# Keys and values of twelve sequences of the second wide attention projected ahead, in the opening of the local layers

## The diff under test

For the first 12 sequences, the keys and values of L2x are projected inside L1f: two sequences before its first round and three, four and three in the first three rounds, where the spins were. ScalarE writes each sequence's masked key halves and its values into one of two staging halves in SBUF, and a DMA stores the 512 KB in DRAM. In L2x the twelve are loaded, straight into the tiles that the scores and the weighing read; TensorE projects their queries where it projected keys, and ScalarE copies those queries out in place of VectorE. Sequences 12 to 15 go the old way.

```diff
...
+GIVEN_GROUPS = (2, 3, 4, 3)
+GIVEN = sum(GIVEN_GROUPS)
...
+        self.dram = nc.dram_tensor(f"given_{name}", (GIVEN, P, 2, 512), F32).ap()
...
             def context_in(s):
-                after(sp, s_V, s.n - 1)
+                if s.n < G:
+                    return
+                after(sp, s_V, s.n - 1 - G)
                 sp.dma_start(cT[:, s.p], c.dram["ctxT"][s.n]).then_inc(s_ctx[s.p], 16)
+
+            def given_keys(s):
+                if s.n < G:
+                    if s.n < 2:
+                        sp.wait_ge(given.s_kept[s.p].sem, given.s_kept[s.p].seen + 16 * (G // 2))
+                    after(sp, s_S, 4 * s.n - 4)
+                    sp.dma_start(kEO[:, s.p].rearrange("p k e t -> p (k e t)"), given.dram[s.n, :, 0]).then_inc(s_kd[s.p].sem, 16)
+
+            def given_values(s):
+                if s.n < G:
+                    if s.n == 0:
+                        sp.wait_ge(s_zero, 2)
+                    after(sp, s_pv, 4 * s.n - 4)
+                    sp.dma_start(vx[:, s.p].rearrange("p h d -> p (h d)"), given.dram[s.n, :, 1]).then_inc(s_vd[s.p].sem, 16)
+
             def get(s):
                 if 3 <= s.n < 3 + SWIFT:
                     sp.wait_ge(s_sum0, TOPK * (s.n - 2))
@@ -578,7 +622,8 @@
             if store is not None:
                 c.dma(sp, "L3b", gbf[:, :], c.dram["row_L3f"].partition_broadcast(P))
...
             def keys(s):
-                pool.wait_ge(s_kc, s.n + 1)
+                if s.n < G:
+                    return
+                pool.wait_ge(s_kc, s.n + 1 - G)
                 for eo in range(2):
                     ins = nc.gpsimd.tensor_tensor(kEO[:, s.p, :, eo], kc[:, s.p],
                                                   c.parity[:, eo, :].unsqueeze(1).broadcast_to([P, KC, P]), ALU.mult)
...
-                pe.wait_ge(s_k, s.n + 1)
+                if s.n < G:
+                    pe.wait_ge(s_kd[s.p].sem, s_kd[s.p].seen + 16 * s.h + 16)
+                else:
+                    pe.wait_ge(s_k, s.n + 1 - G)
...
-                pe.wait_ge(s_ctx[s.p], s.h * 16 + 16)
+                if s.n < G:
+                    if s.n < 2:
+                        spin(nc, c, psS[:, 3], 3)
+                    pe.wait_ge(s_hT, s.n + 1)
+                    project(wq, hT, s, s_Q)
+                    return
+                pe.wait_ge(s_ctx[s.p], (s.h - G // 2) * 16 + 16)
                 if s.n < 2:
                     spin(nc, c, psS[:, 3], 3 if s.n or store is None else 1)
                 pe.wait_ge(s_hT, s.n + 1)
@@ -745,10 +801,14 @@
             def queries(s):
                 if s.n < 2:
                     spin(nc, c, psS[:, 3], 3)
-                pe.wait_ge(s_kc, s.n + 1)
+                if s.n < G:
+                    return
+                pe.wait_ge(s_kc, s.n + 1 - G)
                 project(wq, hT, s, s_Q)
 
             def values_in(s):
+                if s.n < G:
+                    return
...
-                act.wait_ge(s_K, s.n + 1)
-                after(act, s_k, s.n - 1)
+                if s.n < G:
+                    act.wait_ge(s_Q, s.n + 1)
+                    after(act, s_S, s.n * 4 - 4)
+                    for k in range(KC):
+                        ins = nc.scalar.activation(qT[:, s.p, k], psA[:, k * P:(k + 1) * P], ACT.Identity, scale=DH ** -0.5,
+                                                   bias=bq4[:, k:k + 1])
+                    ins.then_inc(s_q, 1)
+                    return
+                act.wait_ge(s_K, s.n + 1 - G)
+                after(act, s_k, s.n - 1 - G)
                 for k in range(KC):
                     ins = nc.scalar.activation(kc[:, s.p, k], psA[:, k * P:(k + 1) * P], ACT.Identity, bias=bk[:, k:k + 1])
                 ins.then_inc(s_kc, 1)
...
+            def context_in(j):
+                if j > 1:
+                    sp.wait_ge(s_kv.sem, s_kv.seen + j - 1)
+                sp.dma_start(cT[:, j % 2], c.dram["ctxT"][j]).then_inc(s_ctx[j % 2].sem, 16)
+
+            def keep(j):
+                sp.wait_ge(s_ek.sem, s_ek.seen + BLANK + j + 1)
+                sp.dma_start(given.dram[j], stage[:, j % 2]).then_inc(given.s_kept[j % 2].sem, 16)
+            context_in(0)
+            context_in(1)
+            for j in range(GIVEN):
+                if j == starts[3]:
+                    shift(Step(0, 0, 0))
+                if j + 2 < GIVEN:
+                    context_in(j + 2)
+                keep(j)
             rounds([(weights_in, 0)])
-            rounds([(shift, -2)])
+            for n in range(1, N):
+                shift(Step(n, n % 2, n // 2))
 
         @block.gpsimd
         def _(pool):
@@ -1626,6 +1729,21 @@
...
+            c.wait(pe, "L2x")
+
+            def context_product(j):
+                bank = psB if j % 2 else psA
+                pe.wait_ge(s_ctx[j % 2].sem, s_ctx[j % 2].seen + 16 * (j // 2) + 16)
+                pe.wait_ge(s_ek.sem, s_ek.seen + BLANK + max(j - 1, 0))
+                for o in range(KC):
+                    for k in range(KC):
+                        nc.tensor.matmul(bank[:, o * P:(o + 1) * P], wk[:, k, o * P:(o + 1) * P], cT[:, j % 2, k],
+                                         start=(k == 0), stop=(k == KC - 1))
+                for k in range(KC):
+                    mm = nc.tensor.matmul(bank[:, D:2 * D], cT[:, j % 2, k], wv[:, k], start=(k == 0), stop=(k == KC - 1))
+                mm.then_inc(s_kv.sem, 1)
+            for j in group(0):
+                context_product(j)
             c.wait(pe, "L1f0")
...
             def values_in(s):
                 after(pe, s_vx, s.n)
+                if s.n < len(GIVEN_GROUPS):
+                    pe.wait_ge(s_ek.sem, s_ek.seen + BLANK + starts[s.n + 1])
                 product(psA[:, :], s, 2, s_v)
 
             def output(s):
                 pe.wait_ge(s_oT, s.n + 1)
                 after(pe, s_x, s.n)
                 after(pe, s_done, s.n - 1)
+                if s.n < 2:
+                    pe.wait_ge(s_ek.sem, s_ek.seen + BLANK + starts[s.n + 3])
                 for k in range(4):
                     mm = nc.tensor.matmul(psB[:, D:2 * D], oT[:, k], part(s, WQKV + k * D, D), start=(k == 0), stop=(k == 3),
...
             def turn(s):
+                if s.n < 3:
+                    pe.wait_ge(s_vx, s.n + 1)
+                    after(pe, s_x, s.n - 1)
+                    for j in group(s.n + 1):
+                        context_product(j)
                 after(pe, s_oT, s.n - 1)
                 after(pe, s_xT, s.n - 2)
                 pe.wait_ge(s_hT, min(s.n + 2, N))
-                if s.n < len(FILL):
-                    spin(nc, c, psP[:, 0], FILL[s.n])
                 for w in range(2):
...
+            c.wait(act, "L2x")
+            for k in range(KC):
+                for e in range(2):
+                    nc.scalar.activation(bkp[:, k, e:e + 1], c.parity[:, e, 0:1], ACT.Copy, scale=bk[:, k:k + 1]).then_inc(s_ek.sem, 1)
+            act.wait_ge(s_ek.sem, s_ek.seen + BLANK)
+
+            def context_copy(j):
+                bank, i = psB if j % 2 else psA, j % 2
+                act.wait_ge(s_kv.sem, s_kv.seen + j + 1)
+                if j > 1:
+                    act.wait_ge(given.s_kept[i].sem, given.s_kept[i].seen + 16 * (j // 2))
+                spread = kept_k[:, i].rearrange("p (k e t) -> p k e t", k=KC, e=2)
+                for k in range(KC):
+                    for e in range(2):
+                        nc.scalar.activation(spread[:, k, e], bank[:, k * P:(k + 1) * P], ACT.Identity, scale=c.parity[:, e, 0:1],
+                                             bias=bkp[:, k, e:e + 1])
+                nc.scalar.activation(kept_v[:, i].rearrange("p (h d) -> p h d", h=H16)[:, :, 0:DH],
+                                     bank[:, D:2 * D].rearrange("p (h d) -> p h d", h=H16), ACT.Copy).then_inc(s_ek.sem, 1)
+
+            def context_copies(s):
+                if s.n < 3:
+                    for j in group(s.n + 1):
+                        context_copy(j)
+            for j in group(0):
+                context_copy(j)
             c.wait(act, "L1f0")
             act.wait_ge(s_one, 4)
 
@@ -1828,7 +1983,7 @@
...
-                    (rows, 1), (gelu_table, -3), (at(gates, 0), -3), (at(gates, 1), -3), (at(gates, 2), -3), (turned, 0)])
+                    (rows, 1), (gelu_table, -3), (at(gates, 0), -3), (at(gates, 1), -3), (at(gates, 2), -3), (context_copies, 0), (turned, 0)])
```

More of the change, by code:

```diff
@@ L266, in wait, with __init__ @@
         eng.wait_ge(self.loaded[name], 16 * n)
+GIVEN_GROUPS = (2, 3, 4, 3)
+GIVEN = sum(GIVEN_GROUPS)
+SPENT = ((("L0x", 32), ("L1x", 48)), (("L0f", 128), ("const", 48)), (("x0", 16), ("x1", 16)), (("x2", 16), ("x3", 16)))
+assert GIVEN % 2 == 0
+class Counted:
+    def __init__(self, sem, seen):
+        self.sem, self.seen = sem, seen
+class Given:
+    def __init__(self, nc, name, loaded, products, copies):
+        self.dram = nc.dram_tensor(f"given_{name}", (GIVEN, P, 2, 512), F32).ap()
```

(48 more changed lines are left out.)

## The program it belongs to

```python
x = x + jnp.tanh(g_ffn[1]) * _L1_ffn_ref(_layernorm(x, axis=-1), ...)      # local layers: 2 layers of windowed attention and MLP
x = x + jnp.tanh(g_xattn[2]) * _L2_xattn_ref(_layernorm(x, axis=-1), ctx_1024, W_kv, W_q, W_proj, b_proj)

def _L2_xattn_ref(x, mem, W_kv, W_q, W_proj, b_proj):
    kv = (mem @ W_kv).reshape(B, Nkv, 2, HEADS, HEAD_DIM)      # 16 heads of 16
    k = kv[:, :, 0].transpose(0, 2, 1, 3)
    v = kv[:, :, 1].transpose(0, 2, 1, 3)
    q = (x @ W_q).reshape(B, Nq, HEADS, HEAD_DIM).transpose(0, 2, 1, 3)
    attn = jnp.einsum('bhqd,bhkd->bhqk', q, k) * SCALE
    attn = jax.nn.softmax(attn, axis=-1)
    out = jnp.einsum('bhqk,bhkd->bhqd', attn, v)
    return out.transpose(0, 2, 1, 3).reshape(B, Nq, C) @ W_proj + b_proj
```

## Baseline

| | before |
|---|---|
| median of 3 runs | 1715.99 us |
| profiled execution, its own time | 1720.75 us |
| its span | 1718.9 us |
| TensorE (matmul) busy | 1632.8 us, 95% |
| VectorE busy | 1181.4 us, 69% |
| ScalarE busy | 965.4 us, 56% |
| GpSimd busy | 930.3 us, 54% |
| mean granted TensorE clock | 0.993 of full |

### One profiled run, no edit

How to read it: one execution, slowest core, us unless ns; L and a number is a source line. 1 busy time by engine, 2 the same in 40 slices (tenths; PEclk the granted TensorE clock), 3 DMA queues, 4 the chain that set the end, 5 groups by cost and what they waited for, 6 DMA issues and landing times. The chain is left out here.

```text
span 1718.9 us, 38864 instructions
## 1 busy us (share of the span) xinstructions
PE 1632.8 (95%) x12068; PEld 1296.1 (75%) x12068; DVE 1181.4 (69%) x3494; ACT 965.4 (56%) x2713; POOL 930.3 (54%) x1247
## 2 busy tenths in 40 slices
PE   6999799979889999999999999989998999999998
PEld 4787578858646777777777777768886888977886
DVE  4787766627657777777777777547887476647875
ACT  3777445537535566665666665547773244437775
POOL 2356676558556555555555555333677244457762
PEclk9999999999999999999999999999999999999999
DMA  4333186556020000000000000012344445542200
GB/s 131 108 113 121 72 253 209 176 206 203 21 109 4 5 5 4 4 5 6 5 4 4 5 6 5 6 50 81 128 164 149 124 135 153 149 139 78 74 27 26
DMA packets 79672, 140.31 MB, mean 82 GB/s; under 512 B 11728, under 2 KB 61104, under 8 KB 77296
## 3 DMA queue, kind: packets, MB, share of 16 engines
q1 hardware_dynamic: 65744, 98.22, 18.6%
q0 software_dynamic: 13728, 39.60, 6.2%
HBM read 84.88 MB, written 50.82 MB: 79 GB/s over the span
## 5 line engine op out<-in xcount | busy, mean ns | idle before, releaser
L1730 PE MATMUL L1f_psQ<-L1f_xT,arena 128*128 128x128 f32 x1408 | 174.0, 277 | 0.9 <-ACT L1f_xT L1804 0.9
L1730 PEld LDWEIGHTS L1f_psQ<-L1f_xT,arena 128*128 128x128 f32 x1408 | 171.1, 194 | 4.4 <-ACT L1f_xT L1804 1.1
L1604 POOL TENSOR_TENSOR L1f_pr<-L1f_pr,L1f_rs 128x512 f32<-128x512 f32 x64 | 66.6, 1040 | 172.8 <-DVE L1f_rs L1906 118.0
L1822 ACT ACTIVATE L1f_sg<-L1f_psQ,vec1f 128x128 f32<-128x128 f32 x192 | 63.4, 364 | 132.3 <-PE L1f_psQ L1730 128.5
L2131 POOL DMA_INDIRECT outs_L2f<-L2f_tiles_ys,L2f_tiles_spot x79 | 76.4, 968 | 105.3 <-DVE L2f_tiles_spot L2415 88.7
L1658 PE MATMUL L1f_psQ<-arena,L1f_hT 128*128 128x512 f32 x256 | 118.4, 606 | 0.6 <-ACT L1f_hT L1811 0.6
L1614 POOL TENSOR_TENSOR L1f_rot<-L1f_qn,L1f_sinT 128x256 f32<-128x256 f32 x128 | 117.8, 951 | 0.0
L1597 POOL TENSOR_TENSOR L1f_rn<-L1f_ss,L1f_root_c 128x8 f32<-128x8 f32 x64 | 105.1, 1644 | 17.3 <-DVE L1f_ss L1896 14.1
L2131 POOL DMA_INDIRECT outs_L0f<-L0f_tiles_ys,L0f_tiles_spot x79 | 75.8, 959 | 42.3 <-ACT L0f_tiles_ys L2290 34.2
L1773 ACT ACTIVATE L1f_pr<-L1f_psS,L1f_mx 128x128 f32<-128x128 f32 x256 | 72.9, 372 | 41.1 <-DVE L1f_mx L1869 41.1
L1945 DVE SCALAR_TENSOR_TENSOR L1f_hid<-L1f_psQ,vec1f,L1f_sg 128x128 f32<-128x128 f32 x192 | 60.7, 343 | 51.0 <-ACT L1f_sg L1822 50.9
(11 more groups left out here) (531 smaller groups left out, 4645.7 us busy)
## 6 DMA issues: line engine op xcount, KB each, us to landing
L0f_tiles_xs<-rows_L0f SPq DMA_DIRECT2D x79, 144.0 KB
L2f_tiles_xs<-rows_L2f SPq DMA_DIRECT2D x79, 144.0 KB, 2.4
arena<-in_w_L2f SPq DMA_DIRECT2D x8, 1120.0 KB, 5.8
arena<-in_w_L1f SPq DMA_DIRECT2D x8, 1088.0 KB, 7.3
L1x_got<-outs_L0f SPq DMA_DIRECT2D x16, 512.0 KB, 4.2
L3x_got<-outs_L2f SPq DMA_DIRECT2D x16, 512.0 KB, 3.3
arena<-in_w_L0f SPq DMA_DIRECT2D x8, 768.0 KB, 4.6
rows_L0f<-zero SPq DMA_DIRECT2D x31, 144.0 KB
```

What stands on the lines that cost most here:

```text
L1604: nc.gpsimd.tensor_tensor(a, a, rs[:, s.p, 4 * r:4 * r + 4].unsqueeze(2).broadcast_to([P, 4, P]), ALU.mult).then_inc(s_scaled, 1)
L1730: mm = nc.tensor.matmul(out, w, xT[:, k], start=(k == 0), stop=(k == KC - 1), skip_group_check=True)
```

## A guess before measuring

Bound in the attention by a loop of ScalarE's exponentials and TensorE's turns, projection, scores and logits, in the local layers' opening by a serial chain; 20 us saved against 18.5 paid, 1715.99 - 1.5 = about 1714.5 us, range 1706 to 1723.

## Measured

About level: a run takes 0.28% more time than it did.

The kernel became slower, by little: 1721.62 us (median of 12 runs, 1718.19 to 1723.01) against 1715.67 us (13 runs, 1712.89 to 1720.46), ratio 1.0028 with a 95% interval of 1.0019 to 1.0037. In a second comparison on another occasion the same two kernels stood at 1719.38 and 1716.13 us, ratio 1.0016 (1.0005 to 1.0027).

The account below looks back on a forecast made before the run.

Parts of the forecast that it names:

- 20 us saved in the attention: Second wide attention: ten rounds give 16 us and the two opening sequences about 4 more, 20 us removed.
- 18.5 paid in the local layers: Opening of the local layers: delays of about 3, 4.5 and 6.5 us in three rounds, plus 4.5 ahead of them.
- leaning to faster: Whole kernel: faster by over 0.2% had chance 0.44, within 0.2% 0.26, slower by over 0.2% 0.30; sign weakly held.
- 1.6 us saved in each of ten rounds of the attention: Attention's steady rounds: TensorE saves 2.1 us, ScalarE's leg shrinks about 0.5, taken as 1.6 a round, 16 us in ten.
- ScalarE's part to shrink by 0.5 us: Loop of the attention's steady round: ScalarE loses its value copy, so its leg shrinks by only about 0.5 us.
- The opening: Start of the second wide attention: its two opening sequences lose links of a serial chain, about 4 us saved.
- strongest way to a slower kernel: Slower store and attention rounds held at 1.3 us saved by VectorE or load waits: about 1721 us; slower overall 0.30.
- That rival's other half: Local layers' opening: the store is slower than the load of that size, costing 1 us more for each group.
- The first two sequences, ahead of the first round: Start of the local layers: two sequences stand ahead of the first turned row and cost 4.5 us.
- the third: Third round of the local layers: products wait for the row sum written at 520.43, a delay of about 6.5 us.
- nothing gives this back: Local layers' opening: a round's chain is serial there, so none of the delays, 18.5 us in all, is recovered.
- the store that holds a staging half: Local layers' first two rounds: a 512 KB store holds a half 3.3 to 4 us; delays about 3 and 4.5.

## Afterwards

### Why the prediction was wrong

The prediction weighed 20 us saved in the attention against 18.5 paid in the local layers and gave 1714.5 us, leaning to faster. Both mechanisms were there and both terms were too large: 14.1 us were saved and 16.3 paid. The gain was too large by 5.9 us and the cost by 2.2, and that turned the sign.

**The main cause of the outcome.** Moving twelve projections out of the attention costs more in the local layers' opening than it saves in the attention. With the twelve projections made, copied and stored in the local layers and the attention left as it was, the kernel took 17.5 us more than the kernel before (ratio 1.0102). With the attention's half alone, which loaded zeros and ones in place of the twelve sequences' keys and values, it took 13.0 us less (0.9924). In the traces of the whole change the two phases are 16.3 us longer and 14.1 us shorter. With eight sequences instead of twelve it was 11.2 longer and 9.8 shorter, and the kernel was still slower (1.0012): at both sizes a sequence costs about 1.4 us and saves about 1.2. At eight, though, 2.4 of the 11.2 us stand in the one round behind the groups, 1.5 from a lower clock and 0.9 from a transfer that landed later.

**The failed step: 1.6 us saved in each of ten rounds of the attention.** A round closes on a loop: ScalarE's exponential blocks, then TensorE's last turns, projection, scores and logits. The prediction took ScalarE's part to shrink by 0.5 us, which leaves the whole query projection, 1.06 us, for TensorE's. The loop went from 9.90 to 8.66 us in the rounds compared. From the start of the last turns to ScalarE's copy of the logits it was 3.65 us (1238.68 to 1242.33) and is 2.75 (1212.02 to 1214.77): 0.90 us less, not 1.06, because the scores now start 1.02 us behind the turns where the projection had started 0.82 behind them. From the logits' copy to the next turns it was 6.25 and is 5.91, 0.34 less. The four blocks themselves moved together by the predicted 0.5 us (from the start of the first to that of the fourth 4.87 us, now 4.35), but the first of them now waits 0.24 us for VectorE's maximum. In the steady rounds that wait is there only twice; what holds the others back was not taken apart. Nine intervals between rounds became shorter, and not ten, by 1.18 us in the mean: 10.6 us where the prediction had 16. The opening gave 3.3 us (the prediction had 4). TensorE was idle for 0.10 us of the round compared before (9.80 us busy of 9.90) and is for 0.56 us now (8.10 of 8.66), so part of the work that it is spared turned into waiting. The prediction had named a round held at 1.3 us by VectorE, or by waits for the loads, as its strongest way to a slower kernel. The size came close to that; the trace shows the wait for VectorE and none for the loads. That rival's other half, a store slower than the 3.3 us of the load, did not come: the stores landed in 2.8 us.

**The cost of the local layers, term by term.** The first two sequences, ahead of the first round, cost 3.8 us (4.5 predicted). The first round was 2.3 us longer (3 predicted), the second 5.3 (4.5), the third 6.9 (6.5). The fourth was 2.0 us shorter, and this the prediction denied ("nothing gives this back"). Before, VectorE waits 3.02 us there for the DMA that shifts the row, and TensorE waits 1.61 us behind it. In the changed kernel that transfer passes while TensorE makes the third group's products. The sum is 16.3 us. That the single delays came out near is in part luck, since they were worked out from the store, which is no main cause (next paragraph), while 1.5 us of the second round's 5.3 came from the clock, which was left out.

**Why the opening was too narrow.** The prediction put the delays of the first two rounds on the store that holds a staging half. With the local layers' half alone and all stores and their waits left out, those rounds were 0.6 and 1.2 us shorter, 1.8 of some 7.6 us. The phase was no faster (679.9 beside 680.0 us), because the clock fell in the third round, which grew by 1.6 us. What fills the time is the projection itself: TensorE's products, 1.9 us from one sequence to the next, the load of the next context, which it awaited for 1.05 us in the second round and 1.50 in the third, then ScalarE's copies, and only then the turned queries. ScalarE took 1.76 us from one sequence's copies to the next, where the prediction had 1.6 (its own rule, five times 0.285, makes 1.43). Its four masked copies took 1.51 us, where four exponentials take 1.14. The page "ScalarE: Activation LUTs" of the Trainium skill, in its section "What ACT_TABLE_LOAD costs", states that each per-partition operand of an activation adds about 93 ns. These copies have two and the exponentials one; by that rule, an estimate from this page, four of them take 0.37 us more. The trace agrees (1.51 - 1.14 = 0.37).

**The clock, which the prediction left out.** Of the 5.3 us by which the second round grew about 1.5 came from TensorE's clock. Behind an idle time of 2.70 us the granted clock was 0.83 in the mean of 10 us, between full speed (2.4 GHz) and half of it, and the scores took 2.08 us instead of 1.16. With throwaway products in that gap, 11 before the scores, they were back at 1.16 us and the round 1.5 us shorter. The Trainium skill, page "TensorE: Matmul & The Clock Gate", section "HAM oscillation — how this bites in real kernels", describes waits between bursts of products that put the engine back to its low clock, so that the next burst starts cold. The trace agrees that the products behind a wait ran slow; the waits of the page's example are longer than the 2.70 us here. Yet this is not the main cause. The kernel with these products stood at 1.0014 beside 1.0016 for the changed kernel. In its one trace, of its slowest execution, another drop near the phase's end took 1.7 us back; for the usual execution a gain of 1.5 us is neither shown nor excluded.

**What stays open.** The traces of the change show 2.2 to 2.4 us more than before. The second comparison (1.0016, 2.7 us) agrees; the first (1.0028, 4.8 us, and at least 3.3 by its interval) has some 1 to 2.5 us beyond that. In eight traces the two unchanged phases behind the attention took 376.8 to 380.2 us together, whichever kernel it was, so this can be scatter or a small cost there; no run tells the two apart. Nor did any run try eight sequences without the late transfer and the low clock behind the groups. By the traces 8.8 us would then be paid and 9.8 saved, an estimate, and the sign could turn.

### What to carry to other kernels

Time that an engine spends on throwaway products is free only as long as the whole chain of the moved work fits into it: here the products fitted nearly, and the load before them and the copies behind them stuck out. When a round is closed by a loop over two engines, price moved work by the part of the loop that it shortens, measured from one wait to the next, and not by its busy time. When gain and cost are both more than ten times their difference, estimate each half by a run of its own. Here two such runs gave 17.5 - 13.0 = 4.5 us, the right sign, yet each carried an interval of more than 2 us either way, about as wide as the net effect of the whole change is large.

### What the hardware showed that was not expected

- The clock falls after short waits, and not always after the same ones. Behind 3.17 us of idle time ahead of the third round's projections it stayed at full level in the changed kernel (the next products took 1.13 us), and fell in the run of the local layers' half alone (2.04 us for the same products). It also fell behind 1.76 and 2.47 us in two other runs; the wait of 1.76 us is there in the second trace of the changed kernel too (1.77), and the 8 products behind it took 1.99 us, not 2.80.
- Time gained in one round was twice lost in the next, with a lower clock there. Without the stores the first two rounds were 1.8 us shorter and the third 1.6 us longer (clock 0.83 where it had been 1.00). With eight sequences the third group's delay was gone and the next interval was 23.82 us instead of 21.46, of which about 1.5 us was the clock. That the one brings the other was not shown.
- Stores of 512 KB were free when nothing waited for them: issued in a burst in the background, with a median of 14.9 us to landing, twelve of them left the local layers at 662.4 us, as before. In the changed kernel they landed in 2.8 us, and holding a staging half they cost the first two rounds some 1.8 us. For the 24 loads of 256 KB in the attention the trace shows no wait of any engine.
